# First batch of a Mamba mixer in two halves: taps and silus of 256 tokens ahead, the rest inside the first chunk's step

**Profiler page.** How to read it: one execution, slowest core, us unless ns; L and a number is a source line. 1 busy time by engine, 2 the same in 40 slices (tenths; PEclk the granted TensorE clock), 3 DMA queues, 4 the chain that set the end, 5 groups by cost and what they waited for, 6 DMA issues and landing times.

```text
span 685.4 us, 12691 instructions
## 1 busy us (share of the span) xinstructions
PE 635.5 (93%) x3888; PEld 551.8 (81%) x3889; DVE 417.0 (61%) x844; ACT 327.4 (48%) x691; POOL 228.0 (33%) x243
## 2 busy tenths in 40 slices
PE   7878989998999869998999999989999999999992
PEld 6667878877877757787888888789999999999992
DVE  4867788888877747777757765553344434344440
ACT  4654673684494325235445454454344444434441
POOL 2015246236316420017830000133254353435431
PEclk9889999999999968999999999999999999999997
DMA  7020000000000008003399770522734546643321
GB/s 241 1 96 20 9 9 18 8 9 15 10 0 17 15 24 348 0 1 117 123 377 410 293 257 31 161 39 46 260 48 130 185 93 218 189 132 54 46 27 20
DMA packets 23107, 70.23 MB, mean 102 GB/s; under 512 B 4032, under 2 KB 15296, under 8 KB 21280
## 3 DMA queue, kind: packets, MB, share of 16 engines
q1 hardware_dynamic: 14560, 59.53, 22.9%
q0 software_dynamic: 8512, 10.26, 9.1%
HBM read 44.54 MB, written 25.24 MB: 102 GB/s over the span
## 4 chain that ended last, share of the span: by engine, by line
PE 62%; DVE 8%; ACT 3%; issue 2%; DMA 1%; POOL 0%; POOLq 0%; DVEq 0%; ACTq 0%
PE bank L1301 17%; PE bank L1303 17%; PE bank L1302 17%; PE bank L1635 3%; PE bank L1419 2%; DVE gate L1050 1%; DVE hl L1052 1%; ACT hh L701 1%; PE bank L1609 1%; PE bank L1459 1%; PE bank L1402 1%; PE bank L1410 1%; DVE res L1059 1%; DMA out_dram<-ry,slot_rows 1%; PE bank L1394 1%
## 5 line engine op out<-in xcount | busy, mean ns | idle before, releaser
L503 POOL DMA_INDIRECT out_dram<-ry,slot_rows x39 | 61.8, 1584 | 109.7 <-ACT ry L766 78.0
L1301 PE MATMUL bank<-ring,xsh 128*128 x234 | 86.6, 370 | 2.0 <-DVE xsl L1246 1.8
L1303 PE MATMUL bank<-ring,xsl 128*128 x234 | 83.0, 355 | 0.0
L1302 PE MATMUL bank<-ring,xsh 128*128 x234 | 82.8, 354 | 0.0
L750 ACT ACTIVATE rg<-bank 128x256 f32<-128x256 f32 (+1 forms) x117 | 40.9, 350 | 78.6 <-PE bank L1303 76.7
L1260 DVE TENSOR_TENSOR rh<-rg,bank 128x256 f32<-128x256 f32 (+1 forms) x117 | 44.0, 376 | 54.8 <-ACT rg L750 54.8
L493 POOL DMA_INDIRECT pair<-xn_d,slot_token x39 | 38.3, 981 | 116.8 <-PE bank L1609 68.7
L1301 PE MATMUL bank<-x2h,ring 128*128 (+1 forms) x160 | 64.0, 400 | 1.9 <-DVE ring L1186 1.7
L1250 DVE TENSOR_TENSOR rhl<-bank,rhh 128x512 fp32r<-128x512 f32 x39 | 27.0, 691 | 61.5 <-ACT rhh L755 61.5
L1302 PE MATMUL bank<-x2l,ring 128*128 (+1 forms) x160 | 63.4, 396 | 0.0
L1303 PE MATMUL bank<-x2h,ring 128*128 (+1 forms) x160 | 63.3, 396 | 0.0
(11 more groups left out here) (252 smaller groups left out, 1701.3 us busy)
## 6 DMA issues: line engine op xcount, KB each, us to landing
whole<-experts_dram SPq DMA_DIRECT2D x8, 1920.0 KB, 9.1
split_d<-ring SPq DMA_DIRECT2D x16, 960.0 KB, 7.9
ring<-split_d SPq DMA_DIRECT2D x4, 3840.0 KB, 12.1
ahead_of<-experts_dram SPq DMA_DIRECT2D x2, 1920.0 KB, 9.5
xn_d<-xn SPq DMA_DIRECT2D x16, 128.0 KB, 1.7
out_dram<-res SPq DMA_DIRECT2D x4, 512.0 KB, 9.5
res<-u_dram SPq DMA_DIRECT2D x1, 1536.0 KB, 9.6
w_in_s<-w_in_dram SPq DMA_DIRECT2D x1, 776.0 KB, 7.3
```

Source lines behind the costliest of these rows:

```text
L503: pool.indirect_dma_start(out_d, bass.IndirectOffsetOnAxis(ap=slot_rows[:, n:n + 1], axis=0), ry[:, n % 2, :], None, bounds_check=(TILES + ...
L1301: pe.matmul(out, ah, bh, start=start, stop=False)
L1302: pe.matmul(out, ah, bl, start=False, stop=False)
L1303: return pe.matmul(out, al, bh, start=False, stop=stop)
```

**Old kernel.**

| | before |
|---|---|
| time, median of 3 | 688.95 us |
| the profiled execution's own time / its span | 687.1 us / 685.4 us |
| mean granted TensorE clock | 0.971 |
| TensorE (PE) busy | 635.5 us, 93% |
| TensorE weight loads (PEld) | 551.8 us, 81% |
| VectorE (DVE) busy | 417.0 us, 61% |
| ScalarE (ACT) busy | 327.4 us, 48% |
| GpSimd (POOL) busy | 228.0 us, 33% |

**Task.**

```python
zxbcdt = u @ W_in.T                                   # u: layer-normed input
z, xBC, dt_raw = jnp.split(zxbcdt, [D_INNER, D_INNER + CONV_DIM], axis=-1)   # 512, 768, 8 columns
xpad = jnp.pad(xBC, ((0, 0), (D_CONV - 1, 0), (0, 0)))
xconv = conv_b + sum((xpad[:, w:w + L, :] * conv_w[:, w] for w in range(D_CONV)))   # 4 taps over time
x, Bm, Cm = split(jax.nn.silu(xconv))                 # 512, 128, 128 columns
dt = jax.nn.softplus(dt_raw + dt_bias)
dA = dt * A                                           # cumulated inside chunks
# scan over chunks of tokens:
#   Y = (C B^T * exp(segment sums of dA)) (x dt) + C state exp(cumulated dA);   y = Y + x * D
yg = y * jax.nn.silu(z)                               # gate; then RMS norm and W_out
```

**Modification.** For batch 0 alone, the taps and silus are made for tokens 0 to 255 ahead of the scan (`half_taps(0, ...)`, `half_silu(0)`), and for tokens 256 to 511 inside the step of chunk 0 (`half_taps(1, ...)`, `half_silu(1)`); chunks 0 and 1 need the first half only. ScalarE takes the exponential and logarithm of dt ahead of features 0 and 2, and TensorE's sums stand ahead of z. Two of the four z tiles move behind the first segments, and their silus into the step of chunk 0. The idle products behind the first transpositions go from 6 to 20. The host lays the projection weights as two contiguous parts, first the columns of xBC and dt (REST), then those of z; the load of z's part is issued behind those of two small tensors.

```diff
--- before.py
+++ after.py
@@ -20,6 +20,7 @@
 CF = XT + 2
 TAPS = 4
 DIN = 2 * DI + 2 * NS + HEADS
+REST = KT * (DIN - DI)
 NE, NSH, INTER = 8, 2, 640
 IT = INTER // P
 GU = KT * 2 * INTER
@@ -39,7 +40,7 @@
 
 HALF1, DOWN0, DOWN1 = KT, KT + 1, KT + 2
 FAR = 8192.0
-IDLE = (16, 6)
+IDLE = (16, 20)
 MASKED = -float(2 ** 100)
 
 
@@ -82,7 +83,8 @@
             return mamba.enter_context(nc.sbuf_tensor(name, shape, dt))
 
 
-        w_in_s = mb("w_in_s", [P, KT, DIN])
+        w_in_s = mb("w_in_s", [P, KT * DIN])
+        w_rest, w_z = w_in_s[:, 0:REST].rearrange("p (k n) -> p k n", k=KT), w_in_s[:, REST:].rearrange("p (k n) -> p k n", k=KT)
         w_out_s = mb("w_out_s", [P, XT, DM])
         zero = mb("zero", [P, DM])
 
...
+        half_step, half_ready = sem("half_step"), sem("half_ready")
@@ -299,10 +302,10 @@
         @block.sync
         def _(sp_):
             sp_.dma_start(res[:, 0:CH, :], res_dram(u_in)[:, 0:CH, :]).then_inc(u0_loaded, 16)
-            sp_.dma_start(w_in_s[:, :, DI:], w_in_d[:, :, DI:]).then_inc(w_in_loaded, 16)
-            sp_.dma_start(w_in_s[:, :, 0:DI], w_in_d[:, :, 0:DI]).then_inc(w_z_loaded, 16)
+            sp_.dma_start(w_in_s[:, 0:REST], w_in_d[:, 0:REST]).then_inc(w_in_loaded, 16)
             sp_.dma_start(conv_s[:], conv_d).then_inc(small_loaded, 16)
             sp_.dma_start(head_s[:], head_d).then_inc(small_loaded, 16)
+            sp_.dma_start(w_in_s[:, REST:], w_in_d[:, REST:]).then_inc(w_z_loaded, 16)
             sp_.dma_start(norm_s[:], norm_d).then_inc(small_loaded, 16)
             sp_.dma_start(router_s[:], router_d).then_inc(small_loaded, 16)
             sp_.dma_start(w_out_s[:], w_out_d).then_inc(w_out_loaded, 16)
@@ -519,8 +522,8 @@
         @block.scalar
         def _(act):
             act.wait_ge(w_in_loaded, 16)
-            act.activation(winh[:, :, DI:], w_in_s[:, :, DI:], ACT.Copy).then_inc(win_split, 1)
-            act.activation(w_dt[:, :, 0:HEADS], w_in_s[:, :, DIN - HEADS:], ACT.Copy).then_inc(win_split, 1)
+            act.activation(winh[:, :, DI:], w_rest, ACT.Copy).then_inc(win_split, 1)
+            act.activation(w_dt[:, :, 0:HEADS], w_rest[:, :, DIN - DI - HEADS:], ACT.Copy).then_inc(win_split, 1)
 
             def front_turned(b):
                 for k in range(KT):
@@ -551,6 +554,14 @@
                 if not isinstance(b, int) or b:
                     act.wait_ge(yg_ready, CH * (b - 1) + c + 1)
                 act.activation(zs[:, c, :], rot(Z0 + c)[:], ACT.Silu).then_inc(zs_ready, 1)
+
+            def half_silu(half):
+
+                lo = half * SEQ // 2
+                for m in range(CF):
+                    act.wait_ge((half_step, conv_step)[half], 6 * (m // 2) + 5 + m % 2)
+                    part = xcs[0][:, m, lo:lo + SEQ // 2]
+                    act.activation(part, part, ACT.Silu).then_inc((half_ready, xc_ready)[half], 1)
 
             def front_silu(b, first, end):
                 for m in range(first, end):
@@ -637,8 +648,13 @@
                             products(*nxt)
                         if three_:
                             second_turned(*three_)
+                    if b == 0 and c == 0:
+                        front_z(0, 2)
+                        front_z(0, 3)
                     if more and c == 0:
                         front_turned(b + 1)
+                    if b == 0 and c == 0:
+                        half_silu(1)
                     if more and c == 1:
                         for m in range(0, 2):
                             front_feature(b + 1, m)
@@ -662,7 +678,7 @@
 
             front_turned(0)
             act.wait_ge(w_z_loaded, 16)
-            act.activation(winh[:, :, 0:DI], w_in_s[:, :, 0:DI], ACT.Copy).then_inc(wz_split, 1)
+            act.activation(winh[:, :, 0:DI], w_z, ACT.Copy).then_inc(wz_split, 1)
             act.wait_ge(small_loaded, 64)
             act.activation(neg_a[:], a_log, ACT.Exp).then_inc(nega_ready, 1)
             act.wait_ge(w_out_loaded, 16)
@@ -670,17 +686,17 @@
                 act.activation(w_out_s[:, f, :], w_out_s[:, f, :], ACT.Copy, scale=norm_s[:, f:f + 1]).then_inc(wout_scaled, 1)
             act.wait_ge(wout_scaled, XT)
             act.activation(wouth[:], w_out_s[:], ACT.Copy).then_inc(wout_split, 1)
+            front_exp(0)
             front_feature(0, 0)
             front_feature(0, 1)
-            front_exp(0)
+            front_log(0)
             for m in range(2, CF):
                 front_feature(0, m)
-            front_log(0)
-            for z in range(CH):
-                front_z(0, z)
             front_cs_high(0)
             front_sums(0)
-            front_silu(0, 0, CF)
+            front_z(0, 0)
+            front_z(0, 1)
+            half_silu(0)
             decays(0, 0, 0)
             products(0, 0)
             front_exps(0)
@@ -828,6 +844,21 @@
                         dve.scalar_tensor_tensor(xcs[b % 2][:, m, :], xp[:, m, w:w + SEQ], conv_w(m, w), xcs[b % 2][:, m, :],
                                                  ALU.mult, ALU.add).then_inc(conv_step, 1)
 
+
+            def half_taps(half, m2):
+
+                lo = half * SEQ // 2
+                step = (half_step, conv_step)[half]
+                for j, w in enumerate(range(TAPS - 2, -1, -1)):
+                    for i in range(2):
+                        m = 2 * m2 + i
+                        if j == 0:
+                            dve.wait_ge(acc0_ready, m + 1)
+                        else:
+                            dve.wait_ge(step, 6 * m2 + 2 * (j - 1) + i + 1)
+                        part = xcs[0][:, m, lo:lo + SEQ // 2]
+                        dve.scalar_tensor_tensor(part, xp[:, m, w + lo:w + lo + SEQ // 2], conv_w(m, w), part,
+                                                 ALU.mult, ALU.add).then_inc(step, 1)
 
             def front_dt_in(b):
                 dve.wait_ge(dt_ps, b + 1)
@@ -984,8 +1015,13 @@
                         scores(*nxt)
                     if three_ and c != 3:
                         second_low(*three_)
+                    if b == 0 and c == 0:
+                        half_taps(1, 0)
                     if more and c == 0:
                         front_low(b + 1)
+                    if b == 0 and c == 0:
+                        half_taps(1, 1)
+                        half_taps(1, 2)
                     if more and c == 1:
                         front_dt_in(b + 1)
                         front_taps(b + 1, 0)
@@ -1000,11 +1036,11 @@
             front_stats(0)
             front_norm(0)
             dve.wait_ge(win_split, 2)
-            dve.tensor_tensor(winl[:, :, DI:], w_in_s[:, :, DI:], winh[:, :, DI:].bitcast(F32), ALU.subtract).then_inc(win_split, 1)
-            dve.tensor_tensor(w_dt[:, :, HEADS:], w_in_s[:, :, DIN - HEADS:], winh[:, :, DIN - HEADS:].bitcast(F32), ALU.subtract).then_inc(win_split, 1)
+            dve.tensor_tensor(winl[:, :, DI:], w_rest, winh[:, :, DI:].bitcast(F32), ALU.subtract).then_inc(win_split, 1)
+            dve.tensor_tensor(w_dt[:, :, HEADS:], w_rest[:, :, DIN - DI - HEADS:], winh[:, :, DIN - HEADS:].bitcast(F32), ALU.subtract).then_inc(win_split, 1)
             front_low(0)
             dve.wait_ge(wz_split, 1)
-            dve.tensor_tensor(winl[:, :, 0:DI], w_in_s[:, :, 0:DI], winh[:, :, 0:DI].bitcast(F32), ALU.subtract).then_inc(wz_split, 1)
+            dve.tensor_tensor(winl[:, :, 0:DI], w_z, winh[:, :, 0:DI].bitcast(F32), ALU.subtract).then_inc(wz_split, 1)
             dve.wait_ge(small_loaded, 64)
             dve.wait_ge(nega_ready, 1)
             front_dt_in(0)
@@ -1022,13 +1058,13 @@
             dve.wait_ge(table_ready, 11)
             dve.tensor_copy(seg_col[P // 2:P], of_head[P // 2:P].rearrange("p (h o) -> p h o", o=1).broadcast_to([P // 2, HEADS, P])).then_inc(diag_ready, 1)
             dve.tensor_copy(seg_row[0:P // 2], of_chunk[0:P // 2].rearrange("p (c o) -> p c o", o=1).broadcast_to([P // 2, CH, P])).then_inc(diag_ready, 1)
-            front_taps(0, 0)
             front_dt_log(0)
-            front_taps(0, 1)
+            half_taps(0, 0)
             front_dt(0)
-            front_taps(0, 2)
+            half_taps(0, 1)
             front_segments(0)
             front_sums(0)
+            half_taps(0, 2)
             x_dt(0, 0)
             for f in range(XT):
                 dve.tensor_scalar(diag_d[:, f, :], ident[:], skip[:, f:f + 1], None, ALU.mult).then_inc(diag_ready, 1)
@@ -1366,7 +1402,9 @@
 
                 n = b * CH + c
                 toks = slice(c * P, (c + 1) * P)
-                if c == 0:
+                if b == 0 and c == 0:
+                    pe.wait_ge(half_ready, XT)
+                elif c == 0 or b == 0 and c == CH // 2:
                     pe.wait_ge(xc_ready, CF * b + XT)
 
                 if not isinstance(n, int) or n > 1:
@@ -1383,7 +1421,9 @@
                 toks = slice(c * P, (c + 1) * P)
                 pe.wait_ge(gb_ready, n)
                 pe.wait_ge(cs_ready, b + 1)
-                if c == 0:
```

(12 more changed lines are left out.)

**Outcome.** Change in run time: +1.0%.

The changed kernel takes 695.62 us (median of 10 runs, 693.38 to 699.40), the kernel before, run beside it, 688.30 us (10 runs, 686.80 to 692.49). The ratio is 1.0104, 95% interval 1.0078 to 1.0130: slower by about 7 us. The forecast was 689.8 us, within 685 to 694.

A forecast was written before the change was run, and what follows sets the result against it. The prediction took waits between TensorE, VectorE and ScalarE to set the pace in the first 60 us, with TensorE busy throughout afterwards. Its terms, -1 + 2, gave about +1 us: 689.8 us, 8 times in 10 between 685 and 694.

The forecast's parts named there:

- The scores about 8 us earlier: Ahead of the first scores, at 43.55 us before: idle products, half taps and half silus save about 8 us.
- 2 us for the idle products: Ahead of the dt products: fourteen more idle products close most of TensorE's 2.39 us gap, saving about 2 us.
- 5 us for the taps: VectorE ahead of the first scores: 18 half taps at about 0.41 us, instead of 0.68 us whole, save about 5 us.
- 1 us for the silus: ScalarE ahead of the first scores: six half silus save another 1 us.
- 18 half taps, 7.3 us: VectorE between the next chunk's scores and y1, busy back to back before: the added half taps take 7.3 us.
- -8 + 7.3, about -1 us: At y1, which TensorE's new state waits for: 8 us saved minus 7.3 us paid back leaves about 1 us gained.
- Half clock behind the wait, about 2 us: TensorE near 55 us: after waiting for VectorE its clock falls to 0.50 on products the rest needs; about 2 us lost.
- some 8 us: TensorE ahead of the new state: it waits some 8 us for VectorE.
- The silus end with the taps and cost perhaps nothing more: ScalarE ahead of the square and decays: six half silus, two z silus and table changes cost perhaps nothing more.
- From 60 us on TensorE is busy throughout, so a delay there reaches the end whole: After the first 60 us: TensorE is always busy, so any delay there reaches the kernel's end whole.
- The way to the other side: Clock stays up over the wait, silus hide, 8 us not all paid back: 684 us; faster by over 0.5% given 0.25.

**Why the prediction was wrong.**

**The main cause.** The changed kernel is slower because 18 half taps were put on VectorE between the scores of chunk 1 and y1, VectorE's instruction that TensorE's new state of chunk 1 waits for. They take 8.85 us there, with no idle time of VectorE among them; TensorE waits 4.22 us for y1, after 2.87 us for ScalarE, and then does its next 9.66 us of work mostly at a granted clock of 0.50. With taps and silus whole again, all ahead of the scan, and everything else of the change kept, the kernel took 690.42 us instead of 695.62 us, level with the 689.15 us of the kernel before beside it (ratio 1.0004, 0.9975 to 1.0032). No run moved the taps alone back and left the silus in halves; that it is the taps is read from the trace, where TensorE waits for VectorE and the silus end in time.

**The size of the loss.** The forecast was 689.8 us, a loss of about 1 us; it was 7.3 us by the medians (688.30 to 695.62), of which 6.1 us stand in the trace at 67.93 us, where batch 1's first feature product starts. The forecast had three steps: the first scores come earlier, y1 is held by the half taps, and TensorE runs at half clock behind its wait. All three happened; what failed is the size of their terms (8 us won, 7.3 and 2 us lost), each taken too favourably.

**"The scores about 8 us earlier": 6.54 us (43.55 to 37.01 us).** The clock of the first features rose from 0.50 to 1.00 as forecast, and six half taps took 2.46 us, 0.41 us each, as estimated. What was mis-sized is what the halving would bring. The forecast counted 2 us for the idle products, 5 us for the taps and 1 us for the silus. With only the 20 idle products and the weights in two parts the scores came at 41.02 us, 2.53 us earlier; with the new order and the two late z tiles as well, but whole taps and silus, at 39.95 us, another 1.07 us. The halving itself brought the last 2.94 us, to 37.01 us, where about 6 had been counted. VectorE's timeline of the changed kernel, and then of the one with whole taps and silus, shows where the rest went:

```profile
27.79 0.35 DVE L899 SCALAR_TENSOR_TENSOR cs_part<-cs_high,sign,cs_part 128x128 f32<-128x128 f32 x1 [1.61 <-ACT cs_part L580]
...
30.25 2.46 DVE L860 SCALAR_TENSOR_TENSOR xc<-xp,conv_s,xc 128x256 f32<-128x256 f32 x6
```

```profile
28.93 0.34 DVE L897 SCALAR_TENSOR_TENSOR cs_part<-cs_high,sign,cs_part 128x128 f32<-128x128 f32 x1
```

Ahead of the segment instructions (cs_part) VectorE has 12 taps. Whole, they keep it busy up to the first of these instructions. Halved, they end early, and VectorE then waits 1.61 us for ScalarE, which has the feature tiles to finish first; of what the 12 gave up only 28.93 - 27.79 = 1.14 us reached the path. The last six, behind the segments, took 2.46 instead of 4.06 us, which is 1.60 us; of the 2.94 us 0.20 are left for the silus. The longer wait for the decays (2.92 us, 1.50 before) is no loss of the halving, for with whole taps in the same order it was 3.13 us.

**"18 half taps, 7.3 us": 8.85 us.** Twelve took 4.82 us, as estimated; the other six took 4.03 us instead of 2.46. Two of these six took 1.26 us each, and each ended 0.3 us behind an instruction of GpSimd. GpSimd's timeline of the changed kernel, and then VectorE's in the stretch of these two:

```profile
46.50 2.02 POOL L428 TENSOR_TENSOR state_d<-state,ecstot 128x512 f32<-128x512 f32 x1
48.49 1.22 POOL L423 TENSOR_TENSOR xdd<-xd,sm 128x512 f32<-128x512 f32 x1
```

```profile
47.55 1.26 DVE L860 SCALAR_TENSOR_TENSOR xc<-xp,conv_s,xc 128x256 f32<-128x256 f32 x1
...
47.55 2.44 DVE L860 SCALAR_TENSOR_TENSOR xc<-xp,conv_s,xc 128x256 f32<-128x256 f32 x2
```

The first ended at 48.81 us (GpSimd's at 48.52), the second at 49.99 us (GpSimd's at 49.71). The Trainium skill, "SBUF — State Buffer", section "SBUF: two separate sides", states that VectorE and GpSimd share a pair of ports as an exclusive lock, which a VectorE instruction with two SBUF inputs needs against a GpSimd instruction that reads SBUF, and that the one that comes second waits out the whole of the other. By that rule these two taps would end just behind GpSimd's instructions; the trace agrees, with 0.79 us more for each than the 0.47 us of an undisturbed one. No run took GpSimd's work away to test it.

So y1 came at -6.54 + 8.71 = +2.17 us, where -8 + 7.3, about -1 us, had been forecast. The 8.71 us are the growth of the stretch from the scores to y1, from 11.73 to 20.44 us; the half taps' 8.85 us account for it. Against whole taps in the same order it grew by 5.83 us only, from 14.61 us, since there VectorE had a wait of 2.33 us in it.

**"Half clock behind the wait, about 2 us": 3.97 us.** The fall of the clock was foreseen; how much work would meet the half clock was not. The wait of "some 8 us" for VectorE was 4.22 us, with 2.87 us for ScalarE shortly ahead of it. From the new state to batch 1's first feature the time grew from 5.69 to 9.66 us. With whole taps and silus it was 5.58 us. With unused products on TensorE in both waits of the changed kernel the clock stayed at 1.00, this stretch took 5.80 us, and the kernel 692.79 us instead of 695.62. The Trainium skill, "TensorE: Matmul & The Clock Gate", section "Part 1: The HAM clock gate (the "warmup" mystery)", states that the clock, 1.2 or 2.4 GHz, is set by how busy TensorE has been of late. By that rule products that nobody reads keep it up as well; the trace agrees, with 1.00 in each of the three windows from 50 to 65 us that had 0.70, 0.64 and 0.50.

Added up, 2.17 - 0.02 + 3.97 = 6.12 us against the +1 us of the forecast; the -0.02 is the new state, 2.15 us late behind a y1 that is 2.17 us late. The remaining 1.2 us of the 7.3 us between the medians is not located. The ten runs of the changed kernel fall in two groups, five from 693.38 to 694.04 us at a mean clock of 0.967 to 0.972 and five from 697.21 to 699.40 us at 0.959 to 0.965, so the median depends on how many fall in which. The changed kernel's profile also has a granted clock of 0.91 from 310 to 330 us, where the kernel before has 1.00.

**"The silus end with the taps and cost perhaps nothing more": right for the half silus, wrong for z.** In the changed kernel ScalarE's decays, late as they were, ended at 60.98 us, before the scan did. But the z silus made TensorE wait 2.87 us ahead of batch 1's transpositions. With the half taps in the step that is hidden in the longer wait for y1: putting all z tiles back ahead of the scan brought nothing (697.86 us). With whole taps it is not hidden: batch 1's first feature then stood at 62.85 us, against 59.27 us where only the idle products and the order of the weights were changed.

**"From 60 us on TensorE is busy throughout, so a delay there reaches the end whole": true of this delay as far as it was followed.** The 6.1 us were still there at 217.3 us, though TensorE was not quite busy throughout (9.19 us of the 10 between 80 and 90 us, before). But a gain did not reach the end: with only the idle products and the weights changed, the work at 208.6 us came 2.6 us earlier than before, and the kernel took 692.43 us (ratio 1.0027, 0.9990 to 1.0064).

**The way to the other side.** The forecast named 684 us, should the clock stay up over the wait. It doesn't by itself, and even with the clock held up by added products the kernel stays slower than before (ratio 1.0047, 1.0017 to 1.0077), for y1 is late all the same.

**What to carry to other kernels.**

Before work is moved off the head of a kernel into its first steady step, find in that step the result that another engine waits for, and add the moved work to the time up to it: here 8.85 us went ahead of y1, and the halving itself brought the first scores only 2.94 us earlier (the other 3.60 us of 6.54 came from the idle products, the order and the late z tiles). What is taken off an engine counts only as far as the engine doesn't then wait for another: VectorE waited 1.61 us for ScalarE behind its shortened taps. If the moved work makes TensorE wait, add what it loses at half clock to the lateness itself; here the second (3.97 us) was larger than the first (2.17 us). Unused products that are to keep the clock up are sized by the trace: one of these is two matmul records of 0.115 us each, and a row of them twice too long (9.10 instead of 4.63 us) gave a time of 696.73 us where the shorter one gave 692.79 (the row in the other wait was halved as well).

**What the runs showed of the hardware that was not expected.**

- Two half taps of VectorE took 1.26 us instead of 0.47 us while GpSimd worked in SBUF, and both ended 0.3 us behind the GpSimd instruction that was running.
- With only the idle products and the layout of the weights changed, a gain of 2.5 us in the first 60 us, kept up to 208.6 us, gave nothing in the time (ratio 1.0027, 0.9990 to 1.0064). Executions of that one kernel spread over 8 us (686.60 to 694.85), and their mean granted clock went from 0.975 to 0.963; the profiled one had 0.91 and 0.83 in two late windows where the kernel before had 1.00. What decides on this stays open.
